# Packing the first batch's queries on the matrix engine, and moving the key packing, the last query chunk and the last scatter, in a four-layer Flamingo kernel

## What was changed

Five things. (1) The first chunk of queries is no longer packed through DRAM: TensorE multiplies the two query parts by 0/1 matrices (`pick`), and ScalarE and VectorE copy the rows from PSUM into the packed queries. (2) On SyncE the third chunk is still stored early, but read back only after the maximum rows of batch 0. (3) The transposes and products of the third chunk, and two gates, move among or behind the scores of batch 0. (4) The keys are packed in the MoE, behind the weight load of expert 5 and ahead of those of experts 6 and 7. (5) GpSimd's preparation of the attention's constants, which waits for layer-1 weights and values, comes ahead of the scatters of expert 6 rather than of expert 7. At the end of the attention the square root, the copy of the last outputs and the first norms of the next layer change their order. A cut of the diff:

```diff
@@ -41,7 +41,7 @@
 FIRST, OTHERS = range(TB), range(TB, T)
 CHUNKS = [range(0, 2), range(2, 4), range(4, 8)]
 X2_BANK = [6, 2]
-X3_BANK, Q_BANK = [0, 2, 0], [4, 6, 2]
+X3_BANK, Q_BANK = [0, 2, 0], [4, 6, 6]
...
@@ -81,7 +82,7 @@
 
 def pair_banks(b, hp):
 
-    return (4 if b else 2) * (hp % 2)
+    return 4 * (hp % 2) if b else 2 * (1 - hp % 2)
...
@@ -247,6 +248,7 @@
...
+        pick = float32r("pick", post["highs"][0] - 2 * 1024, PICK * P // HD).rearrange("p (h w) -> p h w", w=PICK)
...
+            def pack_keys():
+
+                sp.wait_ge(s_kpart, KD)
+                for j in range(2):
+                    sp.dma_start(KP_d[j].rearrange("(c p) t -> p c t", p=P), k_halves[j]).then_inc(s_kpst, 16)
+                sp.wait_ge(s_kpst, 32)
+                sp.wait_ge(s_kvst, 48)
+                for n, j in enumerate(K_PART):
+                    for i in range(2):
+                        sp.dma_start(rows_of(Kp, i, n * HD, (n + 1) * HD), KP_d[j].rearrange("(h i d) t -> i d h t", i=2, d=HD)[i]).then_inc(s_kp, 16)
+                for i in range(2):
+                    sp.dma_start(rows_of(Kp, i, ROWS_QK, ROWS_S), ROW_d[0:1, :].unsqueeze(1).to_broadcast([1, NP, B * S])).then_inc(s_kp, 16)
+                    sp.dma_start(rows_of(Kp, i, ROWS_S, ROWS_ST), ROW_d[1:2, :].unsqueeze(1).to_broadcast([2, NP, B * S])).then_inc(s_kp, 16)
+
             for e in range(RAW, E_N):
                 sp.wait_ge(s_dn, JF * (e - RAW + 1))
                 load_expert(e)
-
...
+                if e == RAW + KD:
+                    pack_keys()
+
             sp.wait_ge(s_dn, JF * (E_N - 2))
...
-            for h, tiles in enumerate(CHUNKS):
+            def store_queries(h, tiles):
+
...
                 sp.wait_ge(s_qp, KD * (h + 1))
                 for j in range(2):
                     sp.dma_start(QP_d[j].rearrange("(c p) t -> p c t", p=P)[:, :, part], q_halves[j][:, :, part]).then_inc(s_qst[h], 16)
...
+
+            def pack_queries(h, tiles):
+
...
                 sp.wait_ge(s_qst[h], 32)
                 for n, j in enumerate(Q_PART):
                     for i in range(2):
                         sp.dma_start(rows_of(Qp, i, n * HD, (n + 1) * HD)[:, :, part],
                                      QP_d[j].rearrange("(h i d) t -> i d h t", i=2, d=HD)[i][:, :, part]).then_inc(s_qpk[h], 16)
 
+            store_queries(1, CHUNKS[1])
+            pack_queries(1, CHUNKS[1])
+            store_queries(2, CHUNKS[2])
+
             def max_rows(b):
 
                 sp.wait_ge(s_nmc, b + 1)
@@ -576,6 +593,7 @@
                         sp.dma_start(rows_of(Qp, i, ROWS_S + j, ROWS_S + j + 1)[:, :, bass.ds(b * S, S)], mT[i * NP:(i + 1) * NP, j, :].bitcast(F32)).then_inc(s_nmd, 16)
 
             max_rows(0)
+            pack_queries(2, CHUNKS[2])
 
...
             for e in range(E_N):
-                if e == E_N - 1:
+                if e == E_N - 2:
                     prepare()
                 add(e)
...
+            def first_queries(n, half):
+
+                act.wait_ge(s_fqp, n + 1)
+                rows = slice(half * ROW_HALF, half * ROW_HALF + ROWS_QK)
+                nc.scalar.activation(Qp[rows, 2 * n:2 * n + 2, 0:S], psum[4 + n % 2][rows, :].rearrange("p (h t) -> p h t", h=2), ACT.Copy).then_inc(s_fq0, 1)
+
+            copy_x3T(0)
+            root(6, OTHERS)
+            root_rms(7, OTHERS)
+            for c in range(KD):
+                query_high(0, c)
+            copy_x3T(1)
+            for c in range(KD):
+                query_high(1, c)
+            first_queries(0, 0)
+            first_queries(1, 0)
+            copy_x3T(2)
+            for c in range(KD):
+                first_queries(2 + c, 0)
+                first_queries(2 + c, 1)
+                query_high(2, c)
...
                         map_weights(MAP_STEPS[b, hp])
-                    if b == B - 1 and hp == 5:
-                        root(8, EARLY)
                 if b == B - 1:
+                    root(8, EARLY)
+                    copy_chunk(b, 3, u)
                     act.wait_ge(s_fT, 2)
                     copy_x4T(0, 0, 1, 0)
                     copy_x4T(1, 1, 1, D)
-                    copy_chunk(b, 3, u)
 
...
+            v.wait_ge(s_dn, JF * (E_N - 1))
+            nc.vector.memset(pick.bitcast(F32), 0.0).then_inc(s_pick, 1)
+            v.wait_ge(s_pick, 1)
+            nc.vector.tensor_copy(pick[:, :, 6 * HD:8 * HD].rearrange("p h (r d) -> p h r d", d=HD),
+                                  ident[:, :].rearrange("p (h d) -> p h d", d=HD).unsqueeze(2).to_broadcast([P, P // HD, 2, HD])).then_inc(s_pick, 1)
...
+            def first_queries_high_rows(n):
+
+                v.wait_ge(s_fqp, n + 1)
+                nc.vector.tensor_copy(Qp[ROW_HALF:ROW_HALF + ROWS_QK, 2 * n:2 * n + 2, 0:S],
+                                      psum[4 + n % 2][ROW_HALF:ROW_HALF + ROWS_QK, :].rearrange("p (h t) -> p h t", h=2)).then_inc(s_fq1, 1)
+
+            normalise(x3n, CHUNKS[1]).then_inc(s_x3n, 1)
+            for c in range(KD):
+                query_low(0, c)
+            normalise(x3n, CHUNKS[2]).then_inc(s_x3n, 1)
+            for c in range(KD):
+                query_low(1, c)
+            for n in range(2):
+                first_queries_high_rows(n)
 
...
-                    if b == B - 1 and hp == 6:
-                        invert_std(8, EARLY)
-                        norm_tile(0, 0)
-                        norm_tile(1, 1)
...
+                if not ahead:
+                    invert_std(8, EARLY)
+                    norm_tile(0, 0)
+                    norm_tile(1, 1)
 
             for hp in range(NP):
                 max_pair(0, hp)
+                if hp < KD:
+                    query_low(2, hp)
             max_parts(0)
             max_copy(0)
+
+            nc.vector.tensor_copy(ones_part[0:1, :], ones_row[0:1, :])
+            link(nc.vector.tensor_copy(bias_parts[0:1, 0:D], bias_row[0:1, :]))
+            nc.vector.tensor_tensor(bias_parts[0:1, D:2 * D], bias_row[0:1, :], bias_parts[0:1, 0:D].bitcast(F32), ALU.subtract).then_inc(s_biasr, 1)
             for hp in range(AHEAD):
...
+            def first_queries(n):
+
+                if n >= 2:
+                    pe.wait_ge(s_fq0, n - 1)
+                    pe.wait_ge(s_fq1, n - 1)
+                for hp in (2 * n, 2 * n + 1):
+                    c = hp // NC
+                    for k in range(4):
+                        h, at = (2 * hp + k // 2) % (P // HD), (6 - 2 * k) * HD
+                        last = nc.tensor.matmul(psum[4 + n % 2][:, (hp % 2) * S:(hp % 2 + 1) * S], pick[:, h, at:at + P],
+                                                q_parts[:, k % 2, c * B * S:c * B * S + S], start=(k == 0), stop=(k == 3))
+                last.then_inc(s_fqp, 1)
+
+            for i in range(2):
+                transpose_x3(i)
+                pe.wait_ge(s_x3Tc, KD * i + KD)
                 for c in range(KD):
-                    for k in range(KD):
-                        last = nc.tensor.matmul(psum[Q_BANK[i] + c][:, 0:n], qg_wT[:, 0, k, c * P:(c + 1) * P], x3T[:, k, at:at + n],
-                                                start=(k == 0), stop=(k == KD - 1))
-                    last.then_inc(s_q, 1)
+                    query(i, c)
+                if i == 0:
+                    pe.wait_ge(s_prepc, MAPS_EARLY)
...
-                    pe.wait_ge(s_mx, g - 1)
+                    pe.wait_ge(s_mx, g if g == NP else g - 1)
...
                 if not ahead:
+                    pv(b, 3)
+                    out_product(b - 1, 1 - u, 0)
                     transpose_x4(0, 0, 1, 0)
                     transpose_x4(1, 1, 1, D)
-                    pv(b, 3)
-                    for lt in range(TB):
-                        out_product(b - 1, 1 - u, lt)
+                    out_product(b - 1, 1 - u, 1)
 
             pe.wait_ge(s_kp, 16 * (2 * len(K_PART) + 6))
-            pe.wait_ge(s_qpk[0], 16 * 2 * len(Q_PART))
-            for hp in range(NP):
+            pe.wait_ge(s_qp, KD)
+            pe.wait_ge(s_pick, 2)
+            first_queries(0)
+            first_queries(1)
+            transpose_x3(2)
+
+            def first_pair(hp):
+
+                pe.wait_ge(s_fq0, (1, 2, 4, 6)[hp // 2])
+                pe.wait_ge(s_fq1, min(hp // 2 + 1, 2))
                 scores(0, hp)
-                if hp == 0:
+
+            pe.wait_ge(s_x3Tc, KD * len(CHUNKS))
+            pe.wait_ge(s_qp, 2 * KD)
+            for c in range(KD):
+                first_pair(c)
+                first_queries(2 + c)
+                query(2, c)
+            for hp in range(KD, NP):
+                first_pair(hp)
+                if hp == KD:
                     pe.wait_ge(s_qp, KD * len(CHUNKS))
-                gate(hp)
+                gate(hp - KD)
             max_transposes(0)
             pe.wait_ge(s_wop, 1)
             for c in range(NC):
@@ -1981,6 +2079,8 @@
```

(52 more changed lines are left out.)

## The computation

```python
x = x + tanh(g_xattn[0]) * L0_xattn(layernorm(x), ctx)       # fp8 products with the context
x = x + tanh(g_ffn[0])   * L0_ffn(layernorm(x), ...)         # 8 experts, top 2, D 256, M 896
x = x + tanh(g_xattn[1]) * L1_xattn(layernorm(x), ctx, mask, ...)
x = x + tanh(g_ffn[1])   * L1_ffn(layernorm(x), A, B, W, bias)   # top 4 of 64 low-rank maps

def L1_xattn(h, mem, mask, ...):
    x = rmsnorm(h, norm_w)
    q = (x @ wq.T).reshape(B, L, 16, 16); k, v from mem likewise
    attn = softmax(where(mask, einsum('blhd,bmhd->bhlm', q, k) / 4, -inf))
    return sigmoid(x @ wg.T) * (einsum('bhlm,bmhd->blhd', attn, v).reshape(B, L, 256) @ wo.T)
```

## The kernel as it stood

| what | us |
|---|---|
| median of three runs (lowest, highest) | 472.06 (471.34, 473.43) |
| profiled execution: its own time, its span | 474.87, 473.1 |
| PE, DVE, ACT, POOL busy | 372.5, 285.3, 233.2, 143.4 |

### Its profile

One profiled execution on the slowest core, in us unless ns is written; L12 is line 12 of the kernel. 1 busy time (PEld: TensorE's weight loads), 2 busy tenths in 40 slices (PEclk: granted clock), 3 DMA queues, 4 the chain that ended last, 5 costly groups with the idle time before them and its releaser, 6 DMA issues.

```text
span 473.1 us, 6970 instructions
## 1 busy us (share of the span) xinstructions
PE 372.5 (79%) x2596; PEld 311.5 (66%) x2596; DVE 285.3 (60%) x554; ACT 233.2 (49%) x408; POOL 143.4 (30%) x140
## 2 busy tenths in 40 slices
PE   0747673699999999999983377758897788999996
PEld 0525562699889898898982245436564446788985
DVE  3997874257558595664621645736765325678871
ACT  1755411457666666765544341325647641555651
POOL 2043315220536547214056000000002102556664
PEclk9886557689999999999996587959999969999998
DMA  8970601304573846689995359993101010000000
GB/s 254 389 278 3 211 0 48 119 24 147 140 244 57 243 150 159 203 262 116 131 234 98 94 103 182 130 121 26 52 5 51 7 42 1 0 12 22 15 24 22
DMA packets 52843, 52.28 MB, mean 111 GB/s; under 512 B 20564, under 2 KB 45446, under 8 KB 52808
## 3 DMA queue, kind: packets, MB, share of 16 engines
q1 hardware_dynamic: 49096, 47.10, 39.4%
q0 software_dynamic: 3712, 4.72, 5.7%
HBM read 40.43 MB, written 11.25 MB: 109 GB/s over the span
## 4 chain that ended last, share of the span: by engine, by line
PE 48%; DVE 19%; DMA 13%; ACT 6%; issue 6%; POOL 4%; SPq 2%; POOLq 0%; DVEq 0%; ACTq 0%
DMA residual_rows<-W,SM 4%; PE PS L1722 4%; PE PS L1724 4%; PE PS L1723 4%; PE PS L1930 3%; PE PS L1898 3%; PE PS L1864 3%; DMA q_packed<-max_rows 3%; PE PS L1741 2%; PE PS L1884 2%; ACT W L1034 2%; PE PS L1743 2%; PE PS L1742 2%; PE PS L1848 2%; DMA W<-in_ctx_dram 2%
## 5 line engine op out<-in xcount | busy, mean ns | idle before, releaser
L1722 PE MATMUL PS<-xT_high,w_high 128*128 128x288 f32 x224 | 67.8, 303 | 4.8 <-DVE SCR L1327 3.3
L1724 PE MATMUL PS<-xT_high,w_low 128*128 128x288 f32 x224 | 67.7, 302 | 0.0
L1723 PE MATMUL PS<-xT_low,w_high 128*128 128x288 f32 x224 | 67.5, 301 | 0.0
L711 POOL DMA_INDIRECT residual_rows<-W,SM x24 | 39.4, 1640 | 83.3 <-ACT W L933 61.4
L1327 DVE TENSOR_TENSOR SCR<-SCR,PS 128x288 f32<-128x288 f32 x56 | 25.3, 452 | 55.4 <-PE PS L1724 47.3
L1228 DVE TENSOR_TENSOR w_low<-W,w_high 128x896 fp32r<-128x896 f32 x48 | 55.3, 1160 | 0.0
L1449 DVE TENSOR_REDUCE SM<-PS 128x4 f32<-128x1024 f32 x32 | 38.5, 1220 | 27.6 <-PE PS L1864 27.6
L1722 PEld LDWEIGHTS PS<-xT_high,w_high 128*128 128x128 f32 x224 | 43.7, 195 | 5.2 <-DVE SCR L1327 3.5
L1034 ACT ACTIVATE W<-PS 128x1024 f32<-128x1024 f32 x32 | 32.8, 1024 | 28.8 <-PE PS L1884 28.7
L860 ACT ACTIVATE w_high<-W 128x896 fp32r<-128x896 f32 x48 | 45.0, 946 | 0.0
L913 ACT ACTIVATE SCR<-PS 128x288 f32<-128x288 f32 x56 | 23.1, 412 | 42.1 <-PE PS L1724 41.6
(11 more groups left out here) (274 smaller groups left out, 850.3 us busy)
## 6 DMA issues: line engine op xcount, KB each, us to landing
W<-in_L_ffn_w_dram SPq DMA_DIRECT2D x24, 896.0 KB, 8.3
k_packed<-key_parts SPq DMA_DIRECT2D x6, 512.0 KB
q_packed<-query_parts SPq DMA_DIRECT2D x12, 128.0 KB, 4.7
q_packed<-query_parts SPq DMA_DIRECT2D x6, 256.0 KB, 9.1
SCR<-inverses SPq DMA_DIRECT2D x12, 128.0 KB, 2.9
X<-in_x_dram SPq DMA_DIRECT2D x2, 512.0 KB, 4.2
W<-in_ctx_dram SPq DMA_DIRECT2D x1, 1024.0 KB, 9.0
residual_rows<-X SPq DMA_DIRECT2D x1, 1024.0 KB, 4.5
```

The lines of the kernel that those rows point to most:

```text
L711: nc.gpsimd.indirect_dma_start(ACC_d[:, :], bass.IndirectOffsetOnAxis(ap=sc_i[0:n, col:col + 1], axis=0), ys[e % 2][0:n, c, :], None, comp ...
L1722: nc.tensor.matmul(dst, hi[:, block], xT_hi[e % 2][:, k, :], start=(k == 0), stop=False)
L1723: nc.tensor.matmul(dst, hi[:, block], xT_lo[e % 2][:, k, :], start=False, stop=False)
L1724: last = nc.tensor.matmul(dst, lo[:, block], xT_hi[e % 2][:, k, :], start=False, stop=(k == KD - 1))
```

## Measured

New time over old: 1.0716, so slower.

The changed kernel takes 506.89 us, the median of four runs (503.4 to 508.61), beside 472.75 us of the kernel before on the same chip. The ratio is 1.0716, with a 95% interval of 1.0647 to 1.0785: slower by 34 us. The profiled execution spans 506.8 us.

A forecast was written before the change was run, and what follows sets the result against it. It took TensorE in the MoE and DMA waits before and between the attention's passes as the bounds. 472 plus 30 lost minus 16.5 gained made 485.5; it predicted 485 us, 465 to 494 in eight cases of ten.

The forecast's parts named there:

- wait for expert 6's weights, with the restart (28 + 2): MoE, middle of expert 5: weights land at 219 behind key packing, stalling ScalarE, then TensorE: plus 28, and 2 for lower clock.
- last scatters follow their results: MoE end: nothing queued ahead of layer-1 weights and values, so last scatters start at about 248.5 instead of 254.1: minus 5.5.
- first queries packed on TensorE: Attention start: chunk 0's store, issue and packing took 11.2 us; extra matmuls, copies and third-chunk work take most back: minus 4.
- third chunk behind the first maximum rows: Attention: first maximum rows need about 1.9 instead of 8.18 us, but batch 1 may be held up: minus 4.5.
- table load and order at the attention's end: End of the attention: one table load and some order there save time: minus 2.5 us.
- order in one queue alone: SyncE's DMA queue in the MoE: works in order, packing holds engines about 30 us, expert 6's weights land 8.3 later.
- the sharing of the engines as the way in which no stall would come: MoE: packing shares engines, expert 6's load causes no stall, only gains stand, about 456 us; chance of over 0.5% faster 0.22.

## Review

### Why it became slower, and what the prediction had right

The main cause is the packing of the keys in the MoE. Done alone on the kernel before, it took 501.1 us (ratio 1.061) and brought a wait of 34.5 us for expert 6's weights; the full change took 506.9 us (ratio 1.072) with a wait of 34.7. With the keys, and the preparation of GpSimd's constants, back in their place, the ratio was 1.0025. In the kernel before the packing was nearly free: it ran behind the last weight load, when only the scatters and layer 1's weights stood in its way.

**The direction.** The prediction said that the key packing would stop the MoE and outweigh all gains, 485 us, 465 to 494. The direction and its reason held; the time lies above the range. The terms of its sum, beside what the two profiled executions show (later or sooner than before, us):

| term | forecast | shown |
|---|---|---|
| wait for expert 6's weights, with the restart (28 + 2) | +30 | +34.3 |
| last scatters follow their results | −5.5 | −5.2 |
| first queries packed on TensorE | −4 | −1.4 |
| third chunk behind the first maximum rows | −4.5 | +6.3 |
| table load and order at the attention's end | −2.5 | −0.3 |
| sum | +13.5 | +33.7 |

Of the 20.2 us that were missing, 10.8 come from the third chunk, whose sign was wrong, 4.3 from the wait, 2.6 from the queries and 2.2 from the end. The steps that failed are these.

**The third chunk behind the maximum rows** was forecast as a gain of 4.5 us: 6.3 saved at the first maximum rows, less 1.8 allowed for later loads that might hold up batch 1. The first maximum rows did serve sooner (from their issue to the first transposed scores 7.0 us instead of 10.3, so 3.3 saved), but the stretch from there to the scores of batch 2 took 9.6 us longer. TensorE waited there for the chunk (1.7 us) and for maximum rows that were issued behind the next layer's loads (5.7 us instead of 2.1), and the same matmuls took 4.7 us longer at a lower granted clock (0.78 instead of 0.91), a term that the forecast does not have. Done alone on the kernel before, the move made it 0.74% slower, 3.5 us. The rest of the 6.3 us is not assigned to a cause.

**The wait for expert 6's weights** was sized too small. The weights were to land at 219 (both key parts ready at 171.5, 9 us to store them, 30 of packing, 8.3 for the weights). Storing took less, and the packing was issued at 177.22; from there the weights needed 45.5 us instead of 38.3 and landed at 222.7. The packing took its 30 us or so (SyncE's queue moved 3.44 MB in the first 31 us, and the packing has 3.34), and the weights behind it 14.7 instead of 8.3, with 4.78 MB moved in that time, of which they are 2.75. ScalarE had been ready from 188.0, not 188.8. It stood still for 34.7 us, and the last expert's results came 34.3 us later. The small terms were sound: the prediction took 2 us off the 30.2 from 188.8 to 219, and TensorE did stand still for 1.8 us less than ScalarE (32.9); it added 2 for the restart, and the first matmuls, at a granted clock of 0.50, lost 1.8 us.

**How the packing does it** was told as order in one queue alone, with the sharing of the engines as the way in which no stall would come. With the packing on ScalarE's own queue, where no weights stood behind it, ScalarE still waited 15.0 us for weights (485.4 us in all), though only half of the packing had been issued when its long wait of 13.6 us began. So sharing does not spare the weights. In one queue order shows too: the two parts of the traffic, 3.44 MB and then 4.78 MB, came one after the other. How much a change of order alone would save of the 34.5 us is not shown, at most 19.5; packing the keys behind expert 6's load (wait of 25.8 us for expert 7's weights, 492.6 us in all) does not tell them apart, as by its trace expert 6's weights (issued from 170.4, 6.6 us to land) were there before the packing was issued (188.1). The Trainium skill, DMA: Bandwidth & Descriptors, section Queues, rings and completion order, says that an engine consumes each ring in order and takes turns between the queue rows that have work, packet by packet. The traces agree with both halves: in one queue the weights moved behind the packing (of the first 3.44 MB at most 0.1 were weights), and with a queue for each they moved beside it and were late all the same (15.0 us of waiting). The profile of the kernel before already had a row for the second half. A scatter on GpSimd's own queue, beside the packing, took 18.4 us to land, and one after it 2.9 (start, length, what):

```profile
217.43 18.38 DMA residual_rows<-W,SM
...
257.88 2.88 DMA residual_rows<-W,SM
```

What the sharing costs beyond taking turns, and why SyncE's queue moves only 112 GB/s during the packing, with all engines busy, and 325 behind it, was not tried.

**The last scatters** were to start 5.5 us sooner after their results. They did: 34.3 us at the last results became 29.1 at the load of X. This needed only the early keys, not the moved preparation: with the keys early and the preparation left where it was, the last scatters did not wait for it (it ended at 278.7, they started with their results at 280.7).

**The first queries on TensorE** were to give 4 us. The first scores came 3.6 us sooner, but the eight pairs took 2.2 us longer, with the third chunk's products between them (1.4 us gained so far). The forecast had taken 7.2 of 11.2 us off for the new work, which was too little. With keys and chunk in their old order, the rest of the change measured 0.5% faster than before, about 2.4 us. At the attention's end the trace of the full change shows 0.3 us gained of the 2.5 forecast (34.0 behind at batch 2, 33.7 at the end).

**The sum of the runs.** Early keys 6.1%, late chunk 0.7%, the rest minus 0.5%: 6.3% in all, beside 7.2 measured. The intervals of the two figures (1.0555 to 1.0661 for the keys, 1.0647 to 1.0785 for the whole) leave room for the difference; whether the parts make each other worse stays open.

### What to carry to other kernels

Before a transfer is moved forward, ask what is issued behind it on the same queue, when that is needed, and how long the moved transfer holds the DMA engines: here some 30 us of packing, at 112 GB/s where weights moved 325, put in front of a load that could have been issued at 172.0 and was needed, landed, at 188.8. A spare share of the DMA engines in a stage (0.53 on average here) is not slack for a long transfer in one piece, and another queue did not make it harmless: 15.0 us of the wait stayed. A transfer taken off one wait by sending it later has to be followed to the wait where it lands next. And where waits seem to cancel, compare the busy time of the same matmuls: here that was 4.1 us that no list of waits shows.

### What the runs showed of the hardware that was not expected

A second queue did not make the weights independent of the packing: with the packing on ScalarE's queue a third of an expert's weights landed 14.6 us after its issue, beside 6.6 for the same loads in the kernel before (medians of six). An issue behind much queued work is itself long: two weight loads took 25.55 us to issue instead of 0.88, and the first maximum row behind the B loads 3.44 instead of about 0.65. SyncE issued nothing else in that time; expert 7's third load went out only at 217.19, behind the 25.55 us. And with equal waits for DMAs (6.2 us each from the first maximum rows to the sums), the same matmuls took 23.9 us of busy TensorE instead of 19.8 when the wait for the third chunk fell among them, at a granted clock of 0.71 instead of 0.77.
